# Six W1 masks on GpSimd, and another order of the layer norms and transposing loads among the projection tiles

**Profiler page.** How to read it: one execution, slowest core, us unless ns; L and a number is a source line. 1 busy time by engine, 2 the same in 40 slices (tenths; PEclk the granted TensorE clock), 3 DMA queues, 4 the chain that set the end, 5 groups by cost and what they waited for, 6 DMA issues and landing times.

```text
span 2811.3 us, 39316 instructions; the slowest of 8 cores (2791.2 to 2811.3 us)
## 1 busy us (share of the span) xinstructions
PE 2677.7 (95%) x13174; PEld 1248.0 (44%) x13174; DVE 1784.1 (63%) x2807; ACT 1135.1 (40%) x1678; POOL 497.5 (18%) x477
## 2 busy tenths in 40 slices
PE   2589999999999998999999999999999999999998
PEld 1244444444444443444444444444444444444444
DVE  4854466589999973454443666666566637666656
ACT  4655555595676642123223334333343311212211
POOL 1001111135555542111100000000000012211211
PEclk9999999999999998999999999999999999999999
DMA  9468888566888889766655588767877873544543
GB/s 287 127 215 272 263 258 277 188 199 184 235 248 242 239 219 229 192 174 169 182 163 135 141 187 176 161 156 163 173 174 160 176 169 121 167 147 157 167 145 124
DMA packets 362163, 531.56 MB, mean 189 GB/s; under 512 B 122865, under 2 KB 231665, under 8 KB 361842
## 3 DMA queue, kind: packets, MB, share of 16 engines
q1 hardware_dynamic: 330578, 442.25, 55.5%
q0 software_dynamic: 31392, 86.80, 13.6%
HBM read 343.50 MB, written 193.59 MB: 191 GB/s over the span
## 4 chain that ended last, share of the span: by engine, by line
PE 74%; DVE 10%; DMA 8%; issue 4%; SPq 2%; ACT 1%; POOL 1%; DVEq 0%; POOLq 0%; ACTq 0%
PE ps L1794 12%; PE ps L1799 12%; PE ps L584 12%; PE ps L2041 10%; PE ps L1500 7%; PE ps L2077 6%; PE ps L1474 6%; DVE sv L1141 2%; PE ps L1004 2%; SPq L468 2%; DMA bq<-h 1%; PE ps L1753 1%; PE ps L1757 1%; DVE W1t L635 1%; DMA wbp<-W1T 1%
## 5 line engine op out<-in xcount | busy, mean ns | idle before, releaser
L584 PE MATMUL ps<-xnT,W1t 128*128 128x512 bf16 x2048 | 462.5, 382 | 16.6 <-DVE W1t L635 10.3
L1882 DVE TENSOR_TENSOR hgs<-sg,ps 128x512 bf16<-128x512 bf16 x192 | 131.9, 687 | 296.3 <-PE ps L1799 194.9
L584 PEld LDWEIGHTS ps<-xnT,W1t 128*128 128x128 fp8e4 x2048 | 201.0, 98 | 251.1 <-issue 26.4
L1940 ACT ACTIVATE sg<-ps 128x512 bf16<-128x512 f32 x192 | 111.8, 597 | 432.8 <-PE ps L1794 432.4
L776 ACT ACTIVATE hst<-ps,b1s 128x512 bf16<-128x512 f32 x256 | 173.1, 689 | 186.3 <-PE ps L584 186.3
L1500 PE MATMUL ps<-wx,uT 128*128 128x512 bf16 x1024 | 226.0, 382 | 8.7 <-ACT zst L1644 6.9
L1474 PE MATMUL ps<-uT,wz 128*128 128x512 bf16 x1024 | 226.8, 382 | 5.9 <-ACT zst L1644 5.9
L1604 DVE TENSOR_TENSOR xst<-ps,bx 128x512 bf16<-128x512 f32 x128 | 86.8, 689 | 177.2 <-PE ps L1500 136.6
L1794 PE MATMUL ps<-xg,wga 128*128 128x512 bf16 x768 | 181.8, 379 | 0.9 <-DVE xst L1604 0.9
L1794 PE MATMUL ps<-xg,wgb 128*128 128x512 bf16 x768 | 181.7, 379 | 0.0
L1799 PE MATMUL ps<-xg,wua 128*128 128x512 bf16 x768 | 181.4, 379 | 0.0
(11 more groups left out here) (266 smaller groups left out, 4390.9 us busy)
## 6 DMA issues: line engine op xcount, KB each, us to landing
h<-hst SPq DMA_DIRECT2D x128, 256.0 KB, 4.1
wst<-W2T POOLq DMA_DIRECT2D x64, 512.0 KB, 7.0
bq<-h SPq DMA_DIRECT2D x64, 512.0 KB, 11.3
gt<-thx SPq DMA_DIRECT2D x56, 512.0 KB, 4.0
hg<-hgs SPq DMA_DIRECT2D x48, 512.0 KB, 4.9
hq<-hg SPq DMA_DIRECT2D x64, 384.0 KB, 3.4
xt<-x SPq DMA_DIRECT2D x32, 512.0 KB, 7.1
wbp<-W1T SPq DMA_DIRECT2D x16, 1024.0 KB, 26.9
```

The source lines that it names most:

```text
L584: i = e.matmul(psum[fbank(n)][:], W1t[dc][:, ft * 128:(ft + 1) * 128], xnT[b % 2][:, dc, :], start=(dc == 0), stop=(dc == 7))
L1882: e.tensor_mul(hgs[j][:, :, ft % 4, :], sg[i % 2].rearrange("p (c t) -> p c t", t=128), psum[2 + i % 2].rearrange("p (c t) -> p c t", t=12 ...
L1940: e.activation(sg[i % 2][:], psum[i % 2][:], AF.Silu, scale=1.0 / 127.0)._wait_ge(pe_g, i + 1).then_inc(act_g, 1)
```

**Timings so far.**

| | us |
|---|---|
| median of 3 runs | 2817.21 |
| lowest, highest | 2809.69, 3272.26 |
| the profiled execution's own time | 2812.88 |
| its span (slowest core; cores 2791.2 to 2811.3) | 2811.3 |
| TensorE busy | 2677.7 (95%) |
| VectorE busy | 1784.1 (63%) |
| ScalarE busy | 1135.1 (40%) |
| GpSimd busy | 497.5 (18%) |

**Reference program.**

```python
# layer 0
def _ternary(w):
    scale = jnp.maximum(jnp.mean(jnp.abs(w)), 1e-08)
    w_t = jnp.clip(jnp.round(w / scale), -1.0, 1.0)
    return w + jax.lax.stop_gradient(w_t - w)
h = jnp.einsum('bsd,fd->bsf', x, _ternary(W1)) + b1
h = jax.nn.gelu(h, approximate=False)
out = jnp.einsum('bsf,df->bsd', h, _ternary(W2)) + b2
...
# layer 1: normed = _layer_norm(layernorm(x)); D 1024, INNER 2048
zxbcdt = u @ W_in + b_in
z = zxbcdt[..., :INNER]                     # silu(z) is used
xs = zxbcdt[..., INNER:2 * INNER]
Bm, Cm, dt = ...
```

**Patch.** Six of the masks (k = 2, 6, 10, 14, 18, 22), until now VectorE's, are made by GpSimd into two new bf16 buffers. In stage C the four steps of a token tile stand at tiles 4tt + (0, 1, 3, 6) instead of 6tt + (0, 2, 4, 7), and the scaling of uT by gamma and beta stands at tile 24 instead of 29. In the first block the steps stay where they were, except that the transposing loads stand at tiles 12, 18, 23 and 25 instead of 7, 13, 19 and 25.

```diff
+    plow = [nc.alloc_sbuf_tensor_at(f"plow{i}", [128, 1024], BF16, offset=BTOK + 2 * K * i) for i in range(2)]
...
+    POOLS = list(range(2, 24, 4))
...
@@ def pool_a(e)
         for k in range(8):
             e.wait_ge(dve_gt, 2 * k + 2)
             e.dma_start(out=gt_d[0, k], in_=thxS[k][:]).then_inc(d_gt0, 16)
+        e.wait_ge(dve_thr, 3)
+        for i, k in enumerate(POOLS):
+            if i >= 2:
+                e.wait_ge(dve_w1, w1_done(POOLS[i - 2]))
+            e.tensor_scalar(plow[i % 2][:], wbig[k], thr[:, 1:2], None, op0=ALU.is_lt).then_inc(pool_const, 1)
         pool_a_rs(e, 1)
...
     def dve_a_w1(e, k):
         fg, dc = k // 8, k % 8
-        if k not in LOW:
+        if k in POOLS:
+            below = plow[POOLS.index(k) % 2]
+            e.wait_ge(pool_const, 7 + POOLS.index(k) + 1)
+        elif k not in LOW:
             below = lt
...
-                               op1=ALU.subtract, saturate=False).then_inc(dve_w1, 2 if k in LOW else 1)
+                               op1=ALU.subtract, saturate=False).then_inc(dve_w1, 2 if k in LOW or k in POOLS else 1)
...
     def at_tile(b, t, k):
 
-        return [(b + 1) * 4 + tt for tt in range(4) if t == 6 * tt + (0, 2, 4, 7)[k] and b + 1 < NB]
+        at = [4 * tt + (0, 1, 3, 6)[k] for tt in range(4)]
+        if b == 0:
+            at = [12, 18, 23, 25] if k == 3 else [6 * tt + (0, 2, 4)[k] for tt in range(4)]
+        return [(b + 1) * 4 + tt for tt in range(4) if t == at[tt] and b + 1 < NB]
...
@@ def dve_c_next(e, b, t)
-        if t == 29 and b + 1 < NB:
+        if t == (24 if b else 29) and b + 1 < NB:
             dve_c_ut(e, b + 1)
```

**After the run.** The kernel needs nearly the same time, 0.23% less.

The changed kernel takes 2810.72 us (median of 18 runs) where the kernel before takes 2815.75 us (18 runs beside it). The ratio is 0.9977, with a 95% interval of 0.9967 to 0.9988: a small gain, 6.5 us (3.4 to 9.3), clear of the noise. Disturbed runs are left out of every comparison, though the medians here still count them. The profiled execution took 2808.5 us, its slowest core spans 2807.0 us.

What follows compares the result with a forecast made beforehand. TensorE, busy 95% of the span, was taken to bound the kernel nearly everywhere. The terms 1.7 + 5 + 3 - 2 made about 8 us, from 2817 (profiled run 2813) to about 2806 us, range 2793 to 2821 us.

Steps and rivals of the forecast that it cites:

- the low clock in this stretch: First block of the layer-1 projections, 1100-1120: 46 matmuls instead of 94, 10.2 us lost, partly to a clock of 0.72.
- The step of 5 us, the z store leaving earlier: First projection block: with the transposing load behind tile 12, the second z store leaves earlier; 5 us won.
- TensorE gets 1.7 us of its wait for the first eight W1t tiles back: W1, first group: TensorE idles 10.3 us; VectorE no longer makes the masks k = 2 and 6; about 1.7 us won.
- The four later masks feed tiles for which TensorE hardly waits: W1, after the first group: four masks, 3.4 us of VectorE time, were given no share of the gain.
- The step of 3 us in block four: Block four, 1300-1340: 5.1 us lost behind xs stores after waits for xu; moving these amid the z tiles wins 3 us.
- The counter-term of 2 us for crowding: Z half of the blocks: loads, stores and transposing loads now share it with the z stores; 2 us back.
- the forecast's way to the other side: Six blocks: closer transposing loads make SyncE wait for xu and hold up a z store; +30 us, about 2840 us.

**Why the prediction was right.**

The forecast was 2806 us (2793 to 2821), about 8 us below the kernel before, from four terms: 1.7 us from the W1 masks, 5 us from the first block of the projections, 3 us from the fourth, less 2 us of new crowding. Measured were 2810.7 us and a gain of 6.5 us (3.4 to 9.3). The total and its sign held; the first and third terms did not come about as they were reasoned. That the total fits so well is partly luck: the two terms that stayed out, 3 us for the fourth block and 2 us against it, nearly cancel. The sum also left its base open: 8 us below the 2817 named there is 2809 us, below the profiled run's 2813 it is 2805 us.

**The main cause of the gain is the first block of the projections.** With only the four transposing loads of that block moved, the block fell from 72.0 to 68.7 us on the median core and from 73.2 to 68.6 us on the mean of the eight. The mean core span fell by 3.2 us (standard error 1.4), with the masks alone by 1.7 us (0.9), and with the later blocks' order alone it rose by 1.8 us (1.7). In four traces with this block unchanged its median is 72.0 to 72.8 us, in the two with its loads moved 68.7 and 69.5. The three parts add up to 3.1 us and the changed kernel as a whole to 6.0 us (2800.2 against 2806.2 us); the difference of 2.9 us has a standard error of 2.6 us, so whether the parts simply add is open. SyncE issues in order, and the load at tile 7 waits until the xu store has landed; the second z store stood behind it. In the kernel before, SyncE's timeline on core 1 (start us, us, line, issue) shows it:

```profile
1074.86 0.39 SPq L1399 DMA_DIRECT2D zs<-zst  x1
1075.35 4.38 SPq L1350 DMA_DIRECT2D xu<-xu  x1
1079.92 1.40 SPq L1346 DMA_DIRECT2D xc<-x  x1
1095.98 1.34 SPq L1361 DMA_TRANSPOSE uT<-xu  x1
1097.63 0.34 SPq L1395 DMA_DIRECT2D bx<-binx  x1
1098.08 0.37 SPq L1399 DMA_DIRECT2D zs<-zst  x1
```

SyncE stands for 14.7 us (1081.32 to 1095.98) before the transposing load, and the z store is issued 23.2 us after the first one. With the load behind tile 12 that is 18.6 us on the median core (23.6 before), and TensorE's wait at the second xs tile fell from 2.3 to 6.9 us to 0 to 2.0 us on the eight cores.

**Part of this gain is the clock.** Of the 4.6 us on the mean of the cores, TensorE's waits gave 2.7 us (10.8 to 8.1 us). The other 1.9 us came from the clock: outside the waits TensorE spent 4.5 instead of 8.3 us at the half level, 1.2 of 2.4 GHz, where it makes about half as many matmuls in the same time. In the kernel before, the clock fell to half on every core around that wait at the second xs tile, in which TensorE stands idle; with the loads moved it did so on none. The forecast had seen the low clock in this stretch and named no share for it.

**The step of 5 us, the z store leaving earlier, named the right wait and was somewhat large**: the block became 3.3 us shorter on the median core and 4.6 us on the mean (2.5 and 4.0 us in the changed kernel); it had been sized from the slowest core, where the block took 76.7 us. As was foreseen, the load of bx, a bias, ahead of the z store still waits for the last x stores, so only 5 us of the 23.6 went; and a new wait for uT, the next block's input, at the end of the block (0.3 to 2.5 us), which the sum had left out, takes some back. The early z store is not the whole mechanism. With only the first load moved by one tile, behind the z store, the z store came as early (18.6 us), but block one stayed at 72.0 us on the median core (71.5 on the mean), with waits for xst, the buffers into which VectorE empties the xs tiles, of up to 3.4 us and for uT of up to 3.5 us. The full gain came only with all the loads farther back.

**The step "TensorE gets 1.7 us of its wait for the first eight W1t tiles back" failed.** That wait is 10.4 us instead of 10.3, and the eighth product starts 13.5 us after the threshold instead of 13.4. Two things had been mis-sized. A mask takes GpSimd 3.25 to 3.74 us, where 3 us had been allowed; and VectorE is held up meanwhile, which had not been counted at all. VectorE's timeline of the changed kernel on core 1:

```profile
86.68 1.93 DVE L645 SCALAR_TENSOR_TENSOR W1t<-wbp,thr,lt 128x1024 fp8e4<-128x1024 f32 x1
88.53 1.27 DVE L645 SCALAR_TENSOR_TENSOR W1t<-wbp,thr,low 128x1024 fp8e4<-128x1024 f32 x1
89.73 2.13 DVE L645 SCALAR_TENSOR_TENSOR W1t<-wbp,thr,plow 128x1024 fp8e4<-128x1024 f32 x1
91.79 1.27 DVE L645 SCALAR_TENSOR_TENSOR W1t<-wbp,thr,low 128x1024 fp8e4<-128x1024 f32 x1
93.09 1.49 DVE L637 TENSOR_SCALAR lt<-wbp,thr 128x1024 fp8e4<-128x1024 f32 x1
...
119.09 0.75 DVE L637 TENSOR_SCALAR lt<-wbp,thr 128x1024 fp8e4<-128x1024 f32 x1
```

Against 1.28 and 0.75 us before, these are 0.65 + 0.85 + 0.74 = 2.2 us more in the first group, against two masks that went, which had taken about 0.97 us each from the product before to the one behind. With GpSimd making the same masks for nobody, and VectorE making all its own, the eighth product slipped to 15.4 us: the overlap itself costs VectorE time, not a late mask.

**The masks still gave their 1.6 us, elsewhere.** "The four later masks feed tiles for which TensorE hardly waits" was true of W1t, and wrong as a reason to count them as nothing. VectorE works in order, and behind the last W1 product stands the work on the next block's gates. The last product starts 1.6 us earlier (64.7 instead of 66.3 us), and with the masks alone the first feed-forward block ends 1.6 us earlier (94.9 instead of 96.5 us from the threshold). With the masks that nobody reads both are 4.2 us later (70.5 and 100.7 us). In both, the end of the block follows the end of W1 one for one. In the trace of the changed kernel itself it ends 1.0 us earlier (95.5 us) and the second block is 0.9 us longer, so the gain is shown for the masks alone, not in that one trace; kernels with this stage unchanged differ there by up to 0.5 us. That the size of the term came out as forecast is chance.

**The step of 3 us in block four failed**: 64.1 us in the changed kernel and 63.5 with the later blocks' order alone, against 62.8 before and 62.0 to 64.3 in the five kernels with this block unchanged. So nothing was won; that it became longer isn't shown.

The forecast put the loss behind xs stores that stand after waits for xu, and that reading fails already in the kernel before. Its core 1, SyncE's issues and VectorE's wait:

```profile
1293.30 0.32 SPq L1422 DMA_DIRECT2D xs<-xst  x1
...
1303.67 1.22 SPq L1361 DMA_TRANSPOSE uT<-xu  x1
```

```profile
1304.31 0.69 DVE L1604 TENSOR_TENSOR xst<-ps,bx 128x512 bf16<-128x512 f32 x1 [7.07 <-DMA xs<-xst]
```

VectorE, and so TensorE, waits for the block's first xs store. SyncE issued it at 1293.30 us, before it stood for xu, and it took 10.9 us to land. On each of the six cores on which TensorE waited for xst, this store was issued 4.4 us after the first xs tile began, took 10.1 to 12.1 us to land, and the wait ended about 1 us behind its landing; a store behind the wait for xu cost TensorE 0.5 us, on one core. In the changed kernel the same store goes out 4.7 to 7.5 us after that tile began and takes 8.3 to 11.8 us to land, and TensorE waits for it on six cores again. Nor were all the loads moved amid the z tiles: the last stands at tile 18, the third xs tile, and SyncE stands 3.6 to 7.6 us before it on the eight cores.

TensorE's waits in block four on core 4, before (59.8 us) and changed (68.6 us):

```profile
PE ps L1465 <- DVE uT L1537: 0.6, 1, 0.6
```

```profile
PE ps L1513 <- DVE xst L1617: 4.2, 1, 4.2
PE ps L1505 <- ACT R L1640: 1.6, 1, 1.6
PE ps L1487 <- ACT zst L1657: 1.0, 1, 1.0
```

VectorE's waits in the changed kernel's block say where the first two come from:

```profile
DVE xst L1617 <- DMA xs<-xst: 10.8, 2, 10.1
DVE R L1566 <- DMA wsT<-dtr: 9.7, 1, 9.7
```

Seven of eight cores wait 1.6 us for R of the mid-stage, which loads R and wsT back from memory in this block and has TensorE transpose R, where four waited 0.3 to 0.9 us before; the zst waits of 0.5 to 2.0 us, on all eight, are new, and the waits for xst (0.9 to 4.2 us on six) are still there (0.9 to 3.0 us on six before); only those for uT (0.6 to 2.8 us on six) are gone. Such a mid-stage stands in this block and in the last, and its small transfers now share the z half with all the others. That they are the cause is argued from these waits; no run moved them alone. Why the first xs store takes so long to land is open too.

**The counter-term of 2 us for crowding** stands against ordinary blocks that became no longer on the median core: blocks five to seven took 57.9 us instead of 58.1 each. The feared mechanism was seen all the same: core 1 of the changed kernel lost 5.3 us in block three (63.4 us), where ScalarE waited 10.72 us for a z store to land and TensorE then idled 3.6 us. With the later order alone TensorE waits for no z store in blocks two, three and five to seven; one core lost 6.8 us in block two to an xs store instead. In these traces it hits single cores in single blocks, where the forecast's way to the other side, a z store held up in all six later blocks, would have cost 30 us.

**On the shared port.** The Trainium skill, "SBUF — State Buffer", section "Who interferes with whom", says that a VectorE instruction in a two-port mode and a GpSimd instruction exclude one another, the second one blocked until the first is through. The trace agrees that the two hold one another up: VectorE's 128x1024 mask takes 1.49 us under a running GpSimd mask and 0.75 us without. It does not agree on full blocking, if the mask runs in such a mode: the one that starts at 93.09 us is through in 1.49 us although GpSimd works on until 95.77 us. The measurement decides. Most products, with two inputs in SBUF, keep their 1.28 us beside a GpSimd mask.

**What to carry to other kernels.**

An engine that only "helps" can cost the helped one nearly what it saves: let it do the work for nobody once, and see by how much the other slips. When a queue issues in order, look at what stands ahead of an urgent transfer and waits for a landing; but a load that is moved back is needed somewhere, so follow it to its reader. Before a wait is blamed on a store that went out late, look which store's landing ended it: it may be one that went out at once. A wait taken from TensorE can also give back clock, so read the granted clock beside the waits. The worth of freeing an engine is read at the next thing in its program that others wait for, not only at the tile it was freed for, and a stage that differs from core to core is to be read on all of them.

**What the runs showed of the hardware.**

- GpSimd takes 3.25 to 3.74 us for a one-input comparison of 128x1024 f32 to bf16, which VectorE does in 0.75 us.
- VectorE's mask that begins while GpSimd makes one takes 1.49 us, always the same; one that began 0.08 us before GpSimd's kept its 0.75 us. Of its products with two inputs in SBUF only two, near the start of GpSimd's first two masks, took longer (1.93 and 2.13 us); the others that ran beside GpSimd kept 1.28 us. Why those two and no others is open.
- 512 KB stores issued near the change of stage need some 20 us to land (20.47 us for xu), while the median of the seven xu stores from 1060 to 1180 us is 6.2 us.
- In block one the granted clock fell to half around TensorE's idle waits, for 3.4 to 10.2 us each time. A second such stretch, around the wait at the second xs tile, stands on 30 of the 32 cores of the four kernels with this block unchanged, and on none of the 16 of the two kernels with its loads moved.
